# A two-layer relational graph attention kernel: logit columns of W1 with the roles of the operands exchanged, and eight k tiles ahead of the pair loop

## The chip, the cores and the metric

One Trainium2 chip; the kernel uses one of its cores. The metric is the device time of one execution in microseconds (us), the median of the runs. Engines: PE is TensorE, PEld its weight loads, DVE VectorE, ACT ScalarE, POOL GpSimd, SP SyncE (it issues most of the transfers).

## The reference

Two layers of relational graph attention over 1250 nodes, 40000 edges and 3 relations, then a residual sum and a layer norm:

```python
def rgat_conv(x, W, q, k, b, src, dst, etype, heads, out_ch, n_nodes):
    xr = jnp.einsum('nd,rdf->rnf', x, W)
    oi = xr[etype, dst]
    oj = xr[etype, src]
    alpha = jax.nn.leaky_relu(oi @ q + oj @ k, NEG_SLOPE)
    m = jax.ops.segment_max(alpha, dst, num_segments=n_nodes)
    e = jnp.exp(alpha - m[dst])
    z = jax.ops.segment_sum(e, dst, num_segments=n_nodes)
    a = e / (z[dst] + EPS)
    msg = (a[:, :, None] * oj.reshape(-1, heads, out_ch)).reshape(-1, heads * out_ch)
    return jax.ops.segment_sum(msg, dst, num_segments=n_nodes) + b
...
h = jax.nn.elu(rgat_conv(x, W1, q1, k1, b1, src, dst, edge_type, 4, 192, n))
x = _layernorm(x + rgat_conv(h, W2, q2, k2, b2, src, dst, edge_type, 1, 768, n))
```

`x` is 1250 x 768, `W1` and `W2` are 3 x 768 x 768, `q1` and `k1` 768 x 4. All in f32.

## The kernel before, in words

The kernel never forms the attention logits from the transformed features. It multiplies W1 of each relation by the 8 **logit columns** (q1 and k1 side by side, the tile `qv1`), and appends the 3 x 8 = 24 resulting columns (`wqk1`) to the first half of W1, so that the first ten units of the feature transform also give the logits. The edges become a dense count matrix `Ct` (30 source tiles x 1280 destinations), built with one-hot matrices.

This study concerns the first 180 us. In them PE does, in a fixed order written out by hand:

- **k tiles of W1** (18: 3 relations x 6). `wt_transposes(i)` (L880) transposes the six 128x128 blocks of k tile `i` into PSUM; ACT copies them to one of two SBUF buffers, `WT[i % 2]` (`wt_out`, L614, two copies). `wq_product(i)` (L892) then multiplies: each block of `WT` stands in the array (128 columns, a weight load each), and the 8 logit columns move through it, six matmuls of f32, each in two passes. ACT copies the 8 columns out (`wq_out`, L606). A product runs two tiles behind the transposes; `wt_out(i)` waits for product `i - 2`, because it overwrites its buffer.
- **x transposes** (L965): 60 blocks of x, in 18 groups over two PSUM banks, copied out by ACT (L649).
- **edge runs** (L958): after the first 24 x transposes PE waits for the semaphore `runs_in` (a gather issued by POOL, L585), and transposes the edge codes. DVE unpacks them (L1185 to L1196), PE sums a flag (L973), DVE reads it (L1198), and only then does DVE start on the one-hots.
- **the pair loop**: 80 pairs. For each, DVE builds one-hots (L1207, two instructions), PE multiplies them (L984, six bf16 matmuls of 240 columns) and ACT copies the counts out (L659). The one-hots have two buffers: those of pair n wait for PE to be done with pair n - 2. What is left of the k tiles is spread over the first pairs by the tables `WT_AT` (transposes) and `WQ_AT` (products). The steps of the first ten units of the feature transform (L910, `unit1_step`, 60 steps) fill the pairs from `T_AT` on.

The tables are these, with `PRE` the number of k tiles that are done ahead of the loop:

```python
PRE = 10
WT_AT = {3 * (i - PRE): i for i in range(PRE, R * KT)}
WQ_AT = {p + 2: i for p, i in WT_AT.items()}
WQ_AT.update({i: PRE - 2 + i for i in range(2)})
T_AT = max(WT_AT) + 4
```

In each iteration PE does the pair's L984 matmuls, then transposes if the pair stands in `WT_AT`, then a product if it stands in `WQ_AT`, then unit steps. ACT handles what PE did in pair n after it has copied the counts of pair n + 1. After the loop come the other 50 units (L910), the maxima, and then both layers' attention (to the end, 1350 us), which the change doesn't touch.

Of the kernel before, what the change touches and what calls it, by code (L numbers as in the profile page):

```python
# [36 lines left out]
def rgat(nc, x, src, dst, etype, W1, q1, k1, b1, W2, q2, k2, b2, out):  # L37
# [50 lines left out]
    with ExitStack() as ctx:  # L88
# [82 lines left out]

        B0_AT = ARENA - KT * (HF + QC)
# [109 lines left out]
        names = """edi_ready ct_final b0_in x2_hi_ready am_ready ah_ready z_acc ot_act o_tr edges_in x_in qv_in bias_in consts x_zero code_ready code_out ranks row_ready rows_in  # L282
# [49 lines left out]
        PRE = 10  # L332
        WT_AT = {3 * (i - PRE): i for i in range(PRE, R * KT)}
# [20 lines left out]
        NB_X = 3 * KT  # L354

# [238 lines left out]
        def _(act):  # L594
# [6 lines left out]
            def wq_out(i):  # L601

                act.wait_ge(S["wq_done"], i + 1)
                r, kt = i // KT, i % KT
                o = wqk1[:, kt, :].rearrange("p (a r h) -> p a r h", a=2, r=R)[:, :, r, :]
                nc.scalar.activation(o, ps[6 + i % 2][:, 0:2 * H].rearrange("p (a h) -> p a h", a=2), copy).then_inc(S["wq_ready"], 1)  # L606
# [38 lines left out]
            for t0 in range(0, NT, XG):  # L645
                for kt in range(KT):
                    w = min(XG, NT - t0) * P
                    act.wait_ge(S["x_tr"], n + 1)
                    nc.scalar.activation(xT[:, kt, t0 * P:t0 * P + w], ps[n % 2][:, 0:w], copy).then_inc(S["xt_ready"], 1)  # L649
                    n += 1  # L650
# [4 lines left out]
            for pair in range(PAIRS):  # L655
# [7 lines left out]
                if pair - 1 in WQ_AT:  # L663
                    wq_out(WQ_AT[pair - 1])
                for n in steps0(pair - 1):
# [197 lines left out]
        def _(pe):  # L863
# [4 lines left out]
            def wt_transposes(i):  # L868
# [8 lines left out]
                if i == KT + 1:  # L877
                    pe.wait_ge(S["edi_ready"], 1)
                for ft in range(KT):
# [4 lines left out]
            def wq_product(i):  # L884

                pe.wait_ge(S["wt_ready"], i + 1)
                if i >= 2:
                    pe.wait_ge(S["wq_ready"], i - 1)
                else:
                    pe.wait_ge(S["qv_in"], 32)  # L890
                for ft in range(KT):
                    last = mm(ps[6 + i % 2][:, 0:2 * H], WT[i % 2][:, ft * P:(ft + 1) * P], qv1[:, ft, :],  # L892
                              start=ft == 0, stop=ft == KT - 1)
                last.then_inc(S["wq_done"], 1)

            def unit1_step(u, kt):

                b, t = UNITS1[u]
                if kt == 0:
                    if u == 0:  # L900
                        pe.wait_ge(S["b0_in"], 16)
                        pe.wait_ge(S["wq_ready"], R * KT)
# [46 lines left out]
            for t0 in range(0, NT, XG):  # L949
                if t0 == 0:  # L950
                    pe.wait_ge(S["x_in"], 16)
                if t0 == XG:
# [8 lines left out]
                for kt in range(KT):  # L961
                    if n >= 2:
                        pe.wait_ge(S["xt_ready"], n - 1)
# [598 lines left out]
```

## Time and profile before

| | us |
|---|---|
| median of 3 runs | 1352.9 (1347.56 to 1354.49) |
| the profiled execution | 1352.16 |
| its span, first to last instruction | 1350.4 |
| mean granted clock of TensorE | 0.975 |

The clock is given as a share of 2.4 GHz: 1.00 is that, 0.50 is 1.2 GHz, and a value between is a mix of the two over the stretch. Windows are given in us from the start of the span. A multiplication or transposition is timed by the distance from its start to that of the next, in the chain of waits, since matmuls overlap and the timeline's own lengths hold the tail of the last.

### The profile page before, as it was taken

The numbers are of one execution on the slowest core, as the hardware profiler recorded it, in microseconds if no ns is written. First come the engines' busy times: TensorE is split into PE (matmuls) and PEld (weight loads), VectorE is DVE, ScalarE is ACT, GpSimd is POOL, SyncE is SP. The second block draws the span as 40 slices with busy tenths as digits, with TensorE's granted clock in tenths as the row PEclk, the third lists the DMA queues.
The fourth block names the chain that finished last, engine by engine and source line by source line (L and its number), as shares of the span: only waits on it lengthen the run. The fifth ranks groups of instructions, "written<-read, shape, count | busy, mean of one in ns | idle before, by whom it ended". The sixth has DMA issues, their size and how long they took to land.

```text
span 1350.4 us, 19310 instructions
## 1 busy us (share of the span) xinstructions
PE 1295.7 (96%) x7042; PEld 1168.5 (87%) x7042; DVE 1069.7 (79%) x1447; ACT 769.7 (57%) x1291; POOL 6.5 (0%) x21
## 2 busy tenths in 40 slices
PE   7989999999989999999999999999979999999995
PEld 6876665666669999999999999999969999999994
DVE  1579989999939989989989976868736667867874
ACT  3345542322159979979979964238534445555552
POOL 1000000000000000000000000000000000000000
PEclk9689999999999999999999999999999999999997
DMA  9212013111153333333333226964477866677561
GB/s 324 72 71 89 24 43 123 47 49 49 37 203 98 104 98 98 99 97 98 100 94 95 63 66 199 294 217 155 165 228 258 271 219 203 218 238 237 190 208 38
DMA packets 84984, 188.38 MB, mean 140 GB/s; under 512 B 8221, under 2 KB 59230, under 8 KB 84898
## 3 DMA queue, kind: packets, MB, share of 16 engines
q1 hardware_dynamic: 84608, 186.49, 41.8%
q8 instruction: 56, 0.92, 0.3%
q0 software_dynamic: 192, 0.57, 0.1%
q14 instruction: 30, 0.25, 0.1%
q10 hardware_dynamic: 98, 0.16, 0.0%
HBM read 147.59 MB, written 39.61 MB: 139 GB/s over the span
## 4 chain that ended last, share of the span: by engine, by line
PE 79%; DVE 13%; ACT 4%; DMA 2%; issue 2%; SPq 0%; ACTq 0%; DVEq 0%
PE ps L1129 23%; PE ps L1074 23%; PE ps L910 14%; PE ps L933 9%; PE ps L984 4%; DVE arena L1254 2%; PE ps L892 2%; DVE arena L1310 2%; PE ps L880 2%; DMA arena<-in_L_gnn_W 1%; DVE arena L1314 1%; ACT arena L686 1%; ACT arena L687 1%; DVE ps L1382 1%; DVE misc L1264 1%
## 5 line engine op out<-in xcount | busy, mean ns | idle before, releaser
L1074 PE MATMUL ps<-arena 128*128 128x193 f32 x2400 | 398.1, 328 | 1.8 <-DVE arena L1314 1.5
L1074 PEld LDWEIGHTS ps<-arena 128*128 128x128 f32 x2400 | 393.6, 190 | 4.2 <-DVE arena L1314 3.6
L910 PE MATMUL ps<-arena,xT 128*128 128x384 f32 (+1 forms) x720 | 246.2, 490 | 0.2 <-issue 0.2
L686 ACT ACTIVATE arena<-arena,misc 128x640 f32<-128x640 f32 x240 | 197.2, 822 | 30.9 <-DVE arena L1310 23.1
L910 PEld LDWEIGHTS ps<-arena,xT 128*128 128x128 f32 x720 | 131.6, 190 | 78.6 <-issue 2.3
L1310 DVE TENSOR_TENSOR arena<-arena 128x1280 f32<-128x1280 f32 x120 | 178.3, 1486 | 24.8 <-ACT arena L687 23.8
L687 ACT ACTIVATE arena<-arena,misc 128x640 f32<-128x640 f32 x240 | 196.1, 817 | 0.0
L1314 DVE SCALAR_TENSOR_TENSOR arena<-arena,Ct 128x1280 f32<-128x1280 f32 x120 | 179.2, 1493 | 14.0 <-DVE arena L1310 9.4
L1129 PE MATMUL ps<-g_hi,x2a 128*128 128x416 f32 (+1 forms) x540 | 155.4, 357 | 10.2 <-DVE g_lo L1469 8.8
L1254 DVE SCALAR_TENSOR_TENSOR arena<-arena,misc 128x1250 f32<-128x1250 bf16 x108 | 155.7, 1510 | 2.2 <-ACT arena L638 2.2
L1129 PE MATMUL ps<-g_hi,x2b 128*128 128x416 f32 (+1 forms) x540 | 152.2, 351 | 0.0
L831 ACT ACTIVATE g_hi<-arena 128x416 fp32r<-128x416 f32 (+1 forms) x90 | 49.9, 554 | 143.7 <-PE ps L1129 140.4
L1207 DVE TENSOR_TENSOR arena<-misc,arena 128x768 bf16<-128x768 bf16 (+1 forms) x160 | 105.9, 728 | 24.7 <-PE ps L984 23.9
L933 PE MATMUL ps<-w_hi,xt_hi 128*128 128x384 f32 (+1 forms) x360 | 122.2, 339 | 1.0 <-DVE w_lo L1361 1.0
L933 PE MATMUL ps<-w_lo,xt_hi 128*128 128x384 f32 (+1 forms) x360 | 121.8, 338 | 0.0
L933 PE MATMUL ps<-w_hi,xt_lo 128*128 128x384 f32 (+1 forms) x360 | 121.1, 336 | 0.0
L1129 PEld LDWEIGHTS ps<-g_hi,x2a 128*128 128x128 f32 x540 | 103.1, 191 | 12.4 <-issue 11.2
L629 ACT ACTIVATE bb<-ps 128x384 f32<-128x384 f32 x60 | 29.8, 497 | 146.9 <-PE ps L910 145.2
L1129 PEld LDWEIGHTS ps<-g_hi,x2b 128*128 128x128 f32 x540 | 101.3, 188 | 1.0
L1129 PE MATMUL ps<-g_lo,x2a 128*128 128x416 f32 (+1 forms) x270 | 96.2, 356 | 0.0
L1469 DVE TENSOR_TENSOR g_lo<-arena,g_hi 128x416 fp32r<-128x416 f32 (+1 forms) x90 | 53.2, 591 | 54.0 <-ACT g_hi L831 54.0
L1129 PE MATMUL ps<-g_lo,x2b 128*128 128x416 f32 (+1 forms) x270 | 94.6, 350 | 0.0
(172 smaller groups left out, 1479.4 us busy)
## 6 DMA issues: line engine op xcount, KB each, us to landing
x2a<-xr_d SPq DMA_DIRECT2D x41, 768.0 KB, 4.4
x2b<-xr_d SPq DMA_DIRECT2D x41, 768.0 KB, 4.4
arena<-xr_d SPq DMA_DIRECT2D x120, 193.0 KB, 2.4
xr_d<-stg SPq DMA_DIRECT2D x60, 384.0 KB, 3.2
arena<-ab_d SPq DMA_DIRECT2D x12, 1280.0 KB, 6.3
xr_d<-bb SPq DMA_DIRECT2D x60, 193.0 KB, 2.4
arena<-in_L_gnn_W SPq DMA_DIRECT2D x5, 2304.0 KB, 9.6
arena<-in_L_gnn_W SPq DMA_DIRECT2D x7, 1152.0 KB, 6.9
```

The source lines that it names most:

```text
L686: nc.scalar.activation(e1[t % 5][:, h, :], abr[:, r, h, :], ACT.Exp, bias=qk1t[:, t, col + R * H:col + R * H + 1])
L687: last = nc.scalar.activation(e2[t % 2][:, h, :], abr[:, r, 2 + h, :], ACT.Exp, bias=ks1[:, t, col:col + 1])
L910: last = mm(unit1_bank(u)[:, 0:w], xT[:, kt, t * P:(t + 1) * P], v, start=kt == 0, stop=kt == KT - 1)
L933: last = mm(unit_bank(u)[:, 0:w], a[:, t, kt, :], v[b % 2][:, kt, 0:w], start=kt == 0 and n == 0, stop=kt == KT - 1 and n == 2)
L984: last = mm(ps[h][:, c * WM:(c + 1) * WM], ohs[n], ohm[n], start=t == 0, stop=t == RUN - 1)
L1074: last = mm(bank1(g, i)[:, o:o + HD + 1], e1[t % 5][:, h, i * P:(i + 1) * P], xring[t % NX][:, o:o + HD + 1], start=False, stop=True, skip ...
L1129: last = mm(ps[k][:, 0:w], x_, a, start=j == 0 and m == 0, stop=j == RS - 1 and m == 2)
L1207: last = V.tensor_tensor(o[:, h * 2 * RUN:(h + 1) * 2 * RUN, :].rearrange("p n (b a) -> p n b a", a=2), iota[:, :].rearrange("p (b a) -> p ...
L1254: last = V.scalar_tensor_tensor(m[:, h, 0:N], cneg[i % NCN][:, 0:N], k, m[:, h, 0:N], ALU.min, ALU.max)
L1310: V.tensor_tensor(e1[t % 5], e1[t % 5], e2[t % 2], ALU.max).then_inc(S["e2_free"], 1)
L1314: V.scalar_tensor_tensor(e1[t % 5], e1[t % 5], 1.0, cc.broadcast_to([P, 2, DH]), ALU.min, ALU.mult).then_inc(S["a_ready"], 1)
L1469: V.tensor_tensor(g_lo[n % NG][:, 0:w], g1[n % NG][:, 0:w], g_hi[n % NG][:, 0:w], ALU.subtract).then_inc(S["a_ready"], 1)
```

## The change

- In `wq_product` the operands change roles: the 8 logit columns stand in the array (a weight load of 8 columns), and 128 columns of `WT` move through it. A product of k tile `kt` gives 8 rows of 128 columns, at bank `6 + kt // 3`; the six products of a relation fill 8 x 768 in banks 6 and 7.
- So the result has to be turned back. Per relation ACT copies the 8 x 768 to a new tile `wqs` (two copies of 384 columns, in `wq_out` at the last k tile), PE transposes it in six blocks (`wq_transposes`), and ACT copies 128 x 48 into `wqk1` (`wq_columns`). The small copy per k tile goes.
- The per-tile wait of a product for `wq_ready` goes; in its place are two waits per relation, at the first and the fourth k tile. The first unit step waits for `wq_ready` at 3.
- `PRE` is 8, and the transposes lie 2.5 pairs apart, not 3. `T_AT` goes from 25 to 26.
- The x transposes go over three PSUM banks, not two. Two waits are new with that: the first of them for `wt_ready` at 6, the transposes of k tile 7 for all x copies (`xt_ready`).

The diff, but for the list of semaphore names, which gains `wqs_ready` and `wq_tr`:

```diff
--- before.py
+++ after.py
@@ -169,6 +169,7 @@
         ohm = [ohm_s[:, i, :] for i in range(NOH)]
         x_sb = Ct[:, :, :].rearrange("p a b -> p (a b)")[:, 0:2 * NT * F].bitcast(F32).rearrange("p (t f) -> p t f", t=NT)
 
+        wqs = take(F)
         B0_AT = ARENA - KT * (HF + QC)
         assert pos[0] <= B0_AT, (pos[0], B0_AT)
         w_b0 = cut(B0_AT, KT * (HF + QC)).rearrange("p (k c) -> p k c", k=KT)
...
@@ -329,8 +330,8 @@
         NST = NG1 * RS
         RING = NX
         PAIRS = NW // 2
-        PRE = 10
-        WT_AT = {3 * (i - PRE): i for i in range(PRE, R * KT)}
+        PRE = 8
+        WT_AT = {5 * (i - PRE) // 2: i for i in range(PRE, R * KT)}
         WQ_AT = {p + 2: i for p, i in WT_AT.items()}
         WQ_AT.update({i: PRE - 2 + i for i in range(2)})
         T_AT = max(WT_AT) + 4
@@ -352,6 +353,7 @@
         HT_OUT_AT = [4, 7, 9]
         XG = 4
         NB_X = 3 * KT
+        XBK = (0, 1, 3)
 
         def bank1(g, i):
 
@@ -600,10 +602,19 @@
 
             def wq_out(i):
 
-                act.wait_ge(S["wq_done"], i + 1)
                 r, kt = i // KT, i % KT
-                o = wqk1[:, kt, :].rearrange("p (a r h) -> p a r h", a=2, r=R)[:, :, r, :]
-                nc.scalar.activation(o, ps[6 + i % 2][:, 0:2 * H].rearrange("p (a h) -> p a h", a=2), copy).then_inc(S["wq_ready"], 1)
+                if kt == KT - 1:
+                    act.wait_ge(S["wq_done"], i + 1)
+                    for b in range(2):
+                        last = nc.scalar.activation(wqs[0:2 * H, b * HF:(b + 1) * HF], ps[6 + b][0:2 * H, 0:HF], copy)
+                    last.then_inc(S["wqs_ready"], 1)
+                if kt == 1 and r:
+                    wq_columns(r - 1)
+
+            def wq_columns(r):
+                act.wait_ge(S["wq_tr"], r + 1)
+                o = wqk1.rearrange("p k (a r h) -> p r k a h", a=2, r=R)[:, r]
+                nc.scalar.activation(o, ps[7][:, HF:HF + KT * 2 * H].rearrange("p (k a h) -> p k a h", k=KT, a=2), copy).then_inc(S["wq_ready"], 1)
 
             def wt_out(i):
 
@@ -646,7 +657,7 @@
                 for kt in range(KT):
                     w = min(XG, NT - t0) * P
                     act.wait_ge(S["x_tr"], n + 1)
-                    nc.scalar.activation(xT[:, kt, t0 * P:t0 * P + w], ps[n % 2][:, 0:w], copy).then_inc(S["xt_ready"], 1)
+                    nc.scalar.activation(xT[:, kt, t0 * P:t0 * P + w], ps[XBK[n % 3]][:, 0:w], copy).then_inc(S["xt_ready"], 1)
                     n += 1
             for i in range(KT, PRE):
                 wt_out(i)
@@ -662,6 +673,8 @@
                     wt_out(WT_AT[pair - 1])
                 if pair - 1 in WQ_AT:
                     wq_out(WQ_AT[pair - 1])
+                if pair - 1 == max(WQ_AT) + 1:
+                    wq_columns(R - 1)
                 for n in steps0(pair - 1):
                     if n % KT == KT - 1:
                         transform_out(n // KT)
@@ -876,6 +889,7 @@
                     pe.wait_ge(S["wt_ready"], i - 1)
                 if i == KT + 1:
                     pe.wait_ge(S["edi_ready"], 1)
+                    pe.wait_ge(S["xt_ready"], NB_X)
                 for ft in range(KT):
                     last = nc.tensor.transpose(ps[wt_bank(i) + ft // 3][:, (ft % 3) * P:(ft % 3 + 1) * P],
                                                weights(r)[:, kt, ft * P:(ft + 1) * P], ident[:, :])
@@ -883,15 +897,27 @@
 
             def wq_product(i):
 
+                r, kt = i // KT, i % KT
                 pe.wait_ge(S["wt_ready"], i + 1)
-                if i >= 2:
-                    pe.wait_ge(S["wq_ready"], i - 1)
-                else:
+                if i == 0:
                     pe.wait_ge(S["qv_in"], 32)
+                if r and kt == 0:
+                    pe.wait_ge(S["wqs_ready"], r)
+                if r and kt == 3:
+                    pe.wait_ge(S["wq_ready"], r)
                 for ft in range(KT):
-                    last = mm(ps[6 + i % 2][:, 0:2 * H], WT[i % 2][:, ft * P:(ft + 1) * P], qv1[:, ft, :],
+                    last = mm(ps[6 + kt // 3][0:2 * H, kt % 3 * P:(kt % 3 + 1) * P], qv1[:, ft, :], WT[i % 2][:, ft * P:(ft + 1) * P],
                               start=ft == 0, stop=ft == KT - 1)
                 last.then_inc(S["wq_done"], 1)
+                if r and kt == 1:
+                    wq_transposes(r - 1)
+
+            def wq_transposes(r):
+
+                pe.wait_ge(S["wqs_ready"], r + 1)
+                for kt in range(KT):
+                    last = nc.tensor.transpose(ps[7][:, HF + kt * 2 * H:HF + (kt + 1) * 2 * H], wqs[0:2 * H, kt * P:(kt + 1) * P], ident[0:2 * H, 0:2 * H])
+                last.then_inc(S["wq_tr"], 1)
 
             def unit1_step(u, kt):
 
@@ -899,7 +925,7 @@
                 if kt == 0:
                     if u == 0:
                         pe.wait_ge(S["b0_in"], 16)
-                        pe.wait_ge(S["wq_ready"], R * KT)
+                        pe.wait_ge(S["wq_ready"], R)
                         pe.wait_ge(S["wt_ready"], R * KT)
                     elif t == 0:
                         pe.wait_ge(*landed(R + b // 2))
@@ -949,6 +975,7 @@
             for t0 in range(0, NT, XG):
                 if t0 == 0:
                     pe.wait_ge(S["x_in"], 16)
+                    pe.wait_ge(S["wt_ready"], KT)
                 if t0 == XG:
 
                     pe.wait_ge(S["runs_in"], 32)
@@ -959,10 +986,10 @@
                     last.then_inc(S["run_tr"], 1)
                     pe.wait_ge(S["x_rest"], 32)
                 for kt in range(KT):
-                    if n >= 2:
-                        pe.wait_ge(S["xt_ready"], n - 1)
+                    if n >= 3:
+                        pe.wait_ge(S["xt_ready"], n - 2)
                     for t in range(t0, min(t0 + XG, NT)):
-                        last = nc.tensor.transpose(ps[n % 2][:, (t - t0) * P:(t - t0 + 1) * P], x_sb[:, t, kt * P:(kt + 1) * P], ident[:, :])
+                        last = nc.tensor.transpose(ps[XBK[n % 3]][:, (t - t0) * P:(t - t0 + 1) * P], x_sb[:, t, kt * P:(kt + 1) * P], ident[:, :])
                     last.then_inc(S["x_tr"], 1)
                     n += 1
             for i in range(KT, PRE):
@@ -987,6 +1014,8 @@
                     wt_transposes(WT_AT[pair])
                 if pair in WQ_AT:
                     wq_product(WQ_AT[pair])
+                if pair == max(WQ_AT) + 1:
+                    wq_transposes(R - 1)
                 for n in steps0(pair):
                     unit1_step(n // KT, n % KT)
```

How the rows of PE stand. L880, L892, L965, L973 and L984 are L894, L909, L992, L1000 and L1011 of the changed kernel; L919 is the new transposes. The numbers behind a name are the shape of the output.

PE before, from the last x transposes into the first pairs:

```order
L965 MATMUL ps<-ident,Ct 128x128 x36
L880 MATMUL ps<-ident,arena 128x128 x6
L892 MATMUL ps<-misc,bb 128x8 x6
L880 MATMUL ps<-ident,arena 128x128 x6
L892 MATMUL ps<-misc,bb 128x8 x6
L880 MATMUL ps<-ident,arena 128x128 x6
L892 MATMUL ps<-misc,bb 128x8 x6
L880 MATMUL ps<-ident,arena 128x128 x6
L892 MATMUL ps<-misc,bb 128x8 x6
L973 MATMUL ps<-onesf,small 1x1
L984 MATMUL ps<-arena 128x240 x6
```

PE of the change, over the same place:

```order
L992 MATMUL ps<-ident,Ct 128x128 x36
L894 MATMUL ps<-ident,arena 128x128 x6
L909 MATMUL ps<-bb,misc 8x128 x6
L894 MATMUL ps<-ident,arena 128x128 x6
L909 MATMUL ps<-bb,misc 8x128 x6
L1000 MATMUL ps<-onesf,small 1x1
L1011 MATMUL ps<-arena 128x240 x6
L894 MATMUL ps<-ident,arena 128x128 x6
L909 MATMUL ps<-bb,misc 8x128 x6
L1011 MATMUL ps<-arena 128x240 x6
L909 MATMUL ps<-bb,misc 8x128 x6
L919 MATMUL ps<-ident,arena 128x8 x6
```

Two k tiles have moved from ahead of the flag sum into the loop, and the first turning back stands in the second pair.

PE before, the last pairs ahead of the unit steps (L910):

```order
L984 MATMUL ps<-arena 128x240 x12
L892 MATMUL ps<-misc,bb 128x8 x6
L984 MATMUL ps<-arena 128x240 x6
L880 MATMUL ps<-ident,arena 128x128 x6
L984 MATMUL ps<-arena 128x240 x12
L892 MATMUL ps<-misc,bb 128x8 x6
L984 MATMUL ps<-arena 128x240 x12
L910 MATMUL ps<-arena,xT 128x408
```

PE of the change, over the same place (L936 is L910):

```order
L894 MATMUL ps<-ident,arena 128x128 x6
L909 MATMUL ps<-bb,misc 8x128 x6
L1011 MATMUL ps<-arena 128x240 x12
L909 MATMUL ps<-bb,misc 8x128 x6
L1011 MATMUL ps<-arena 128x240 x6
L919 MATMUL ps<-ident,arena 128x8 x6
L1011 MATMUL ps<-arena 128x240 x6
L936 MATMUL ps<-arena,xT 128x408
```

The last turning back stands one pair ahead of the first unit step, which needs its result.

## Rows read from the trace of the kernel before

**Rows 1.** Page: the granted clock in 40 slices of 33.8 us, tenths of 2.4 GHz.

```profile
PEclk9689999999999999999999999999999999999997
```

**Rows 2.** Windows: stretch and length; PE, PEld, DVE, ACT, POOL busy (instructions); clock; DMA; GB/s.

```profile
50.93:106.52 55.59, 51.00 (x325) 44.18 (x325) 33.91 (x52) 21.99 (x77) 0.20 (x4) 0.72 0.13 44
```

**Rows 3.** Timeline of PE (start, length) around the start of the pair loop.

```profile
26.85 5.09 PE L965 MATMUL ps<-ident,Ct 128*128 128x128 f32 x24
31.78 0.58 PE L958 MATMUL ps<-ident,arena 80*128 80x80 f32 x6
...
38.76 0.82 PE L880 MATMUL ps<-ident,arena 128*128 128x128 f32 x6
...
48.42 0.19 PE L973 MATMUL ps<-onesf,small 128*1 128x1 f32 x2
50.93 0.36 PE L984 MATMUL ps<-arena 128*128 128x240 bf16 x1 [2.32 <-DVE arena L1207]
```

**Rows 4.** Timeline of DVE over the same stretch.

```profile
32.40 0.66 DVE L1185 CAST arena<-ps 128x480 int32<-128x480 f32 x1 [9.46 <-PE ps L958]
...
43.17 0.65 DVE L1196 TENSOR_REDUCE small<-arena 128x1 f32<-128x480 f32 x1
48.65 0.15 DVE L1198 CAST smalli<-ps 1x1 uint32<-1x1 f32 x1 [4.83 <-PE ps L973]
```

**Rows 5.** Timeline of POOL: the second gather of edge runs.

```profile
24.42 0.91 POOL L585 DMA_INDIRECT arena<-code_d,smalli  x1 [0.30 <-issue]
```

**Rows 6.** The line of that gather (L585): time from issue to landing.

```profile
DMA to landing us min/median/max: 6.5/6.5/6.5
```

**Rows 7.** Chain of waits (start, length): a k tile and a pair, at either clock.

```profile
24.64 2.36 PE ps L892 x12
...
40.82 0.71 PE ps L880 x6
41.53 1.24 PE ps L892 x12
...
44.76 1.37 PE ps L880 x6
...
55.93 1.21 PE ps L984 x6
```

**Rows 8.** Timeline of all engines: three pairs of the loop at full clock.

```profile
80.69 0.78 PE L984 MATMUL ps<-arena 128*128 128x240 bf16 x6
...
81.30 0.82 PE L880 MATMUL ps<-ident,arena 128*128 128x128 f32 x6
...
83.23 0.79 PE L984 MATMUL ps<-arena 128*128 128x240 bf16 x6 [0.50 <-DVE arena L1207]
83.29 0.88 ACT L614 ACTIVATE bb<-ps 128x384 f32<-128x384 f32 x2
84.06 0.63 ACT L659 ACTIVATE Ct<-ps 128x240 uint16<-128x240 f32 x2
...
84.22 1.59 PE L892 MATMUL ps<-misc,bb 128*128 128x8 f32 x12 [0.19 <-ACT bb L614]
...
85.66 1.36 PE L984 MATMUL ps<-arena 128*128 128x240 bf16 x6
```

**Rows 9.** Groups of instructions, 50.93 to 106.52: busy, mean ns | idle before, releaser.

```profile
L1207 DVE TENSOR_TENSOR arena<-misc,arena 128x768 bf16<-128x768 bf16 (+1 forms) x52 | 35.0, 728 | 21.7 <-PE ps L984 21.7
```

**Rows 10.** Chain of waits from the loop's unit steps on.

```profile
108.24 0.69 PE ps L910 x2
...
118.72 0.69 PE ps L910 x2
120.03 1.38 PE ps L910 x4
122.02 0.69 PE ps L910 x2
...
180.37 69.75 PE ps L910 x216
```

More of the change, by code:

```diff
@@ L280, in rgat @@
         BANK2 = (4, 5, 6, 3)
-        names = """edi_ready ct_final b0_in x2_hi_ready am_ready ah_ready z_acc ot_act o_tr edges_in x_in qv_in bias_in consts x_zero code_ready code_out ranks row_ready rows_in
+        names = """wqs_ready wq_tr edi_ready ct_final b0_in x2_hi_ready am_ready ah_ready z_acc ot_act o_tr edges_in x_in qv_in bias_in consts x_zero code_ready code_out ranks row_ready rows_in
         off_ready runs_in run_tr flag_sum flag_tot flag_ready x_tr xt_ready wt_tr wt_ready wq_done wq_ready
```

## The prediction

> **What bounds the kernel now.** I read the clock of the page first. It is near full speed everywhere but in the second to fourth of the forty slices, up to about 135 us [rows 1]. The change lies in that part, and what comes behind it keeps its instructions, so the question is only when the part ends. In the windows, the first 25 pairs of the loop, 50.93 to 106.52, ran at a mean clock of 0.72 [rows 2]: 0.50 for 56% of the stretch, 1.00 for the rest, since (1 - 0.72) / 0.5 = 0.56.
>
> The groups of that stretch show who waits. DVE's one-hots are busy for 35.0 us and idle for 21.7 us, behind PE [rows 9]. PE works for 51.0 of 55.6 us [rows 2]. **PE at half clock is the bound** there. From 107 us on a pair with a unit step takes 120.03 - 118.72 = 1.31 us [rows 10], one-hots and PE both close to full; so DVE can do a pair in 1.31 us, and 27 pairs in 35, far less than PE takes here.
>
> The chain of waits gives the price at each clock [rows 7]. Six transposes take 1.37 us at 1.2 GHz and 0.71 at 2.4. A product takes 2.36 and 1.24, although only 8 columns move: it is six matmuls in two passes, each with a weight load. A pair takes 1.21 us, and at full clock 81.30 - 80.69 = 0.61 [rows 8].
>
> What PE did before its clock changed: 24 x transposes, 128 columns each, took 4.93 us from 26.85 on, 0.206 us each. After more transposes and nothing else, six took 0.82 us with their tail at 38.76 [rows 3]. Then it alternated transposes and products with 8 moving columns, never idle, and the clock fell: 1.24 us for a product at 41.53, 1.37 for transposes at 44.76 [rows 7].
>
> The start of the loop hangs on two chains. The gather lands at 24.42 + 6.5 = 30.92 [rows 5, 6]; PE gets to it at 31.78 [rows 3]. DVE then works from 32.40 to 43.17 + 0.65 = 43.82, and waits 4.83 us for PE [rows 4], which still has two more k tiles to do and comes to the flag sum at 48.42 [rows 3]. The first pair starts 2.51 us later, at 50.93.
>
> **The change part by part.**
>
> *Products turned.* Per k tile 12 passes now move 128 columns. The trace has no f32 matmul of 128 columns that isn't a transpose. Nearest above are the units of 384 columns, 69.75 / 216 = 0.323 us a pass [rows 10], so 0.1077 for 128, and 1.29 us a product at full clock, 2.58 at half. The upper end is the transposes' 0.71 / 6 = 0.118 a pass, 1.42 us. I take 1.29, since those units also have two passes. In PE time this part gains nothing: 1.24 becomes 1.29. Whatever it gains must come from the clock.
>
> *The clock.* The new product moves as many columns, without a pause, as the x transposes that stood before the rise, and the old one stood before each fall. I take it that the clock stays at 1.00 once it has risen. What speaks against it is the second rival.
>
> *Start of the loop.* With `PRE` 8 two k tiles fall in before the flag sum, and 2 x (0.71 + 1.29) = 4.0 us come back in the loop. PE gets to the gather early and waits: 30.92. The run transposes take 32.40 - 31.78 = 0.62 us, so DVE starts at 31.54 and its 11.42 us end at 42.96. PE meanwhile: x transposes 6.4 us (32.40 to 38.76), two k tiles 4.0, and up to 0.5 for the new wait for the last x copy, together 42.4. So DVE is last now, by little. The third bank for x saves short waits for ACT's copies: costed at nothing, under DVE's unpacking. The new wait for `wt_ready` is also free, the copy being a product old. The first pair starts at 42.96 + 2.51 = 45.5: **5.4 us earlier**. Ends: 3.6 if PE stays at half clock up to the gather (four products of +0.22 each, so 32.7, not 30.9), and 5.4, as the gather's landing is not moved.
>
> *Pairs 0 to 26*, up to the end of the first unit step of pair 26. Before: 50.93 to 108.24 + 0.69 = 108.93 [rows 10], 58.0 us. Now, at full clock: 27 pairs x 0.61 = 16.5; 10 transposes x 0.71 = 7.1; 12 products x 1.29 = 15.5; 3 turnings back, 1.9; one step 0.69. Together 41.7 us. A turning back is six weight loads of 128 columns, one pass: half of an old product, 0.62 us; ends 0.42 (the six run transposes, 31.78 to 32.20) and 1.24.
> To this come waits. The three pairs from 80.69 to 85.66 took 4.97 us at full clock [rows 8], with 3 x 0.61 + 0.71 + 1.24 = 3.78 of work, so 0.40 us a pair are waits, for one-hots (0.50) and for ACT's `WT` copy (0.19). With 1.54 us of work a pair, not 1.26, DVE is less often late: I take 0.33, or 8.9 us, ends 0.25 and 0.40 (6.8 and 10.8).
> At the end of the chain of columns PE waits for ACT twice. In pair 25 ACT has to copy the counts (0.63) and then twice 384 columns (0.88) before the last turning back, and in pair 26 the counts and the columns before the unit step. That is 1.5 and about 0.8 us, of which the 0.33 above holds a part: 1.6 us added, ends 0 and 2.3. The other five waits of the new scheme are for copies that ACT has done a pair or more before: nothing; if ACT were late they would cost one copy each, 0.9 us.
> PE stands idle ahead of the first pair, so the clock may be low there: 5 us at half clock cost 2.5, ends 0 and 2.5, taken as 1.2.
> Sum 41.7 + 8.9 + 1.6 + 1.2 = 53.4 us against 58.0: **4.6 us less**.
>
> *ACT.* It loses 18 copies of 8 columns and gains 6 of 384 and 3 of 48; it waits most of the stretch, so nothing. *SP.* The loads of W1 behind `wq_done` start earlier, one ahead of the loop and the third after the last product, ahead of units that come after 180 us; nothing waits for them now.
>
> *Unit steps.* 60 steps over 54 pairs, not 55: one more pair has two steps. Such a pair takes 122.02 - 120.03 = 1.99 us, not 1.31 [rows 10]: **0.7 us more**.
>
> **Sum:** -5.4 - 4.6 + 0.7 = -9.3 us. From 180.37 on [rows 10] all is as before. The profiled execution took 1352.2 us, 0.7 under the median, so 1343. With the ends of the terms the case reaches from 1339 to 1347.
>
> **The rivals.**
>
> *The clock is low up to the loop* (the gain ahead of the loop goes). If the clock doesn't rise over the k tiles ahead of the gather, or falls in the wait for it, x transposes and the two k tiles are done at 1.2 GHz: 32.7 + 0.6, 36 transposes x 0.206 = 7.4, two k tiles x (1.37 + 2.58) = 7.9. PE comes to the flag sum at 48.6, and the loop starts at 51.1. The sum is then +0.2 - 4.6 + 0.7 = -3.7: 1348.5. Against it: the clock rose within those very transposes before [rows 3]. The Trainium skill, page TensorE: Matmul & The Clock Gate, Part 4, says of transposes that the full clock "doesn't engage" for them; by that rule this stretch would stay slow. The trace disagrees: the rise came after a stretch of nothing but transposes. Chance 0.15.
>
> *The clock in the loop stays as it was*: slower than before. Only 8 of the array's 128 columns hold weights in the new product; if that leaves the clock as low as the old product did, the added work is all loss. At half clock the 27 pairs cost 32.7 + 13.7 + 31.0 + 3.5 + 1.4 = 82.3 us, with the 1.6 us wait 83.9, against 52.2 at full clock. With the old share of 0.56 at half clock: 52.2 + 0.56 x 31.7 = 70.0, 12.0 more than before; the start gains 3.6 only; the steps cost 0.7. That is +9.1: 1361. It is no gain from a share of 0.27 on, and slower by 0.5% from 0.49 on; wholly at half clock it would be 1375. For it: no row shows a matmul with so few stationary columns. Against it: the clock fell only in stretches with products of 8 moving columns. Chance 0.15.
>
> *DVE takes over*: if every product is hidden, the 27 pairs can't fall under DVE's 35 us, which the sum doesn't reach; this rival only moves the wait per pair, in the bounds above.
>
> **How the numbers follow.** A measurement of this kernel can tell about 0.5%, 6.8 us: faster means under 1346.1, slower over 1359.7. Forecast 0.70, first rival 0.15, second 0.15. Of the forecast's case 0.60 lies under 1346.1 and 0.10 above; the first rival is no change; of the second 0.11 is over 1359.7. So faster 0.60, same 0.29, slower 0.11. The range 1339 to 1357 holds the forecast's case and the first rival, and leaves out most of the second (0.13) and 0.06 below.
>
> **What would show it.** Right: clock above 0.9 over the first 25 pairs; the first pair at 45 to 46 us, released by DVE; a product 1.3 us from start to start; the first unit step some 54 us after the first pair; the long row of units starting near 171 us. Wrong: a clock near 0.7 in the loop (second rival), a first pair at 50 us released by PE (first rival), or pairs of over 2 us at full clock, which would be waits for ACT that I costed at nothing.

## The result, and the profile after

| | before | changed |
|---|---|---|
| median of 20 runs, us | 1350.6 (1346.6 to 1354.5) | 1347.0 (1345.2 to 1348.9) |
| the profiled execution | 1352.2 | 1348.3 |
| its span | 1350.4 | 1346.5 |
| mean granted clock | 0.975 | 0.984 |

The ratio is 0.9975, with a 95% interval of 0.9964 to 0.9986: 3.6 us faster, which is real and under the 0.5% that the prediction called a change. It forecast -9.3 us. The median of the three runs of before that were known then (1352.9), and its profiled execution, lay on the slow side of the kernel's spread.

Where the time went, from the two traces, in us. The stretches join without a gap, and the last two columns are differences to before.

| stretch | before | changed | forecast | measured |
|---|---|---|---|---|
| up to the first pair | 50.93 | 47.06 | -5.4 | -3.9 |
| from there to the end of pair 26's unit step | 58.00 | 55.12 | -4.6 | -2.9 |
| from there to the end of the pair loop | 71.44 | 73.70 | +0.7 | +2.3 |
| the rest of the span | 1170.03 | 1170.62 | 0 | +0.6 |

The span is 3.9 us shorter. The rest of the span has the same instructions in every kernel here, and took from 1168.0 (experiment 1) to 1171.8 us in the profiles.

The page, and windows of the changed kernel (length; busy time of PE, PEld, DVE, ACT and POOL; clock; DMA share; GB/s):

```profile
span 1346.5 us, 19324 instructions
...
PEclk9899999999999999999999999999989999999997
```

```profile
47.06:52.00 4.94, 4.93 (x30) 3.68 (x30) 2.57 (x4) 0.63 (x2) 0.00 (x0) 0.65 0.95 381
47.06:102.18 55.12, 46.74 (x388) 35.90 (x389) 37.37 (x56) 25.44 (x81) 0.20 (x4) 0.97 0.28 103
...
101.16:105.68 4.52, 4.52 (x17) 2.79 (x18) 2.22 (x4) 0.63 (x2) 0.00 (x0) 0.62 0.76 307
```

The clock's first digits read 9, 8, 9, where they read 9, 6, 8 [rows 1]. Ahead of 25 us the granted clock reads 1.00 in both kernels, also where a product took 2.36 us; there the lengths tell the clock. The clock over the pairs is 0.97, where it was 0.72 [rows 2]: **the mechanism did what was forecast**. Two stretches are not at full clock, the first pairs (0.65) and the first unit steps (0.62).

The timeline of PE (start, length) up to the third pair, and DVE's and POOL's rows that answer to [rows 4] and [rows 5]:

```profile
13.30 1.48 PE L909 MATMUL ps<-bb,misc 128*8 128x128 f32 x12
...
31.88 1.06 PE L985 MATMUL ps<-ident,arena 80*128 80x80 f32 x6 [6.40 <-DMA arena<-code_d,smalli]
32.73 6.96 PE L992 MATMUL ps<-ident,Ct 128*128 128x128 f32 x36
...
47.06 1.23 PE L1011 MATMUL ps<-arena 128*128 128x240 bf16 x6 [2.32 <-DVE arena L1236]
...
51.45 0.79 PE L1011 MATMUL ps<-arena 128*128 128x240 bf16 x6
52.17 1.48 PE L909 MATMUL ps<-bb,misc 128*8 128x128 f32 x12
53.58 0.54 PE L919 MATMUL ps<-ident,arena 8*128 8x8 f32 x6
54.05 0.79 PE L1011 MATMUL ps<-arena 128*128 128x240 bf16 x6
54.67 0.82 PE L894 MATMUL ps<-ident,arena 128*128 128x128 f32 x6
```

```profile
32.98 0.66 DVE L1214 CAST arena<-ps 128x480 int32<-128x480 f32 x1 [9.35 <-PE ps L985]
...
43.76 0.65 DVE L1225 TENSOR_REDUCE small<-arena 128x1 f32<-128x480 f32 x1
```

```profile
25.11 0.91 POOL L587 DMA_INDIRECT arena<-code_d,smalli  x1 [0.30 <-issue]
```

From the first product on, at 13.30, the clock is up (it takes 1.4 us, and 2.36 before), and PE is through with the early x transposes long before the gather. Then it stands idle for 6.40 us, and the six run transposes take 32.73 - 31.88 = 0.85 us, not the 0.42 of before. DVE starts at 32.98, and is the last to finish ahead of the loop, at 43.76 + 0.65 = 44.41. That part went as forecast, 1.45 us late. In the loop, a product takes 53.58 - 52.17 = 1.41 us, and the pair ahead of it 52.17 - 51.45 = 0.72, where the pair ahead of transposes takes 54.67 - 54.05 = 0.62 (starts, from the timeline).

The timeline of ACT and PE at one of five waits of one kind in the loop, and the chain of waits (start, length) at the last turning back:

```profile
56.83 1.40 PE L1011 MATMUL ps<-arena 128*128 128x240 bf16 x12
...
58.17 0.88 ACT L625 ACTIVATE bb<-ps 128x384 f32<-128x384 f32 x2
58.91 0.67 ACT L670 ACTIVATE Ct<-ps 128x240 uint16<-128x240 f32 x2
...
59.11 1.48 PE L909 MATMUL ps<-bb,misc 128*8 128x128 f32 x12 [0.87 <-ACT bb L625]
60.52 0.52 PEld L1011 LDWEIGHTS ps<-arena 128*128 128x128 bf16 x6 [0.22 <-DVE arena L1236]
...
61.15 0.82 PE L894 MATMUL ps<-ident,arena 128*128 128x128 f32 x6
```

```profile
97.63 0.63 ACT Ct L670 x2
98.26 0.73 ACT arena L609 x2
99.03 0.54 PE ps L919 x6
99.57 0.72 PE ps L1011 x6
100.29 0.87 issue
101.16 1.02 PE ps L936 x2
102.18 1.20 PE ps L1011 x6
103.38 1.37 PE ps L936 x2
104.76 0.93 PE ps L1011 x6
```

First fence: the product at 59.11 waits 0.87 us for ACT's `WT` copy, which came behind the counts of the pair before. Second: the chain leaves PE twice, for ACT's counts and its copies of 384 columns (PE idle for 1.44 us by the timeline), and for 0.87 us ahead of the first unit step, in which ACT copies counts and the last columns. That step then takes 1.02 us and the next 1.37, in place of 0.69, and the two pairs 1.20 and 0.93, in place of 0.61. The loop ends at 175.88, by the chain of waits; it was 180.37 [rows 10]:

```profile
175.88 71.04 PE ps L936 x220
```

### The profile page after: what moved, and what is told of

Read it like the earlier page. It is cut to its first block, busy times and chain, and to the rows that moved or that the text cites. A ratio compares the mean times of both kernels' runs of the same rounds, so it can differ in the third digit from the quotient of the medians.

```text
span 1346.5 us, 19324 instructions
## 1 busy us (share of the span) xinstructions
PE 1279.8 (95%) x7060; PEld 1147.0 (85%) x7060; DVE 1069.8 (79%) x1447; ACT 769.5 (57%) x1282; POOL 6.5 (0%) x21
## 4 chain that ended last, share of the span: by engine, by line
PE 76%; DVE 14%; ACT 4%; DMA 3%; issue 2%; SPq 0%; DVEq 0%; POOL 0%; ACTq 0%
PE ps L1158 23%; PE ps L1103 23%; PE ps L936 14%; PE ps L959 9%; PE ps L1011 4%; DVE arena L1283 2%; DVE arena L1339 2%; DVE arena L1343 1%; PE ps L909 1%; ACT arena L699 1%; DMA arena<-in_L_gnn_W 1%; DMA arena<-code_d,smalli 1%; ACT arena L700 1%; DVE ps L1411 1%; DVE misc L1293 1%
## 5 line engine op out<-in xcount | busy, mean ns | idle before, releaser
L936 PE MATMUL ps<-arena,xT 128*128 128x384 f32 (+1 forms) x720 | 246.8, 491 | 0.9 <-issue 0.9
L936 PEld LDWEIGHTS ps<-arena,xT 128*128 128x128 f32 x720 | 131.9, 191 | 79.6 <-issue 3.2
L1158 PE MATMUL ps<-g_hi,x2a 128*128 128x416 f32 (+1 forms) x540 | 155.3, 357 | 10.5 <-DVE g_lo L1498 9.1
```

The source lines that it names most:

```text
L936: last = mm(unit1_bank(u)[:, 0:w], xT[:, kt, t * P:(t + 1) * P], v, start=kt == 0, stop=kt == KT - 1)
L1158: last = mm(ps[k][:, 0:w], x_, a, start=j == 0 and m == 0, stop=j == RS - 1 and m == 2)
```

## The experiments

All figures are medians, with the ratio to the kernel before, run beside it on the same chip, and its 95% interval. The kernel before had medians from 1349.9 to 1352.6 us in these groups of runs, the two ends on one chip. So neither medians nor ratios of different groups tell less than some 2 to 3 us, and the end of the pair loop in the profiles is given too.

**1. Moved columns without changing the roles.**

```diff
-                    last = mm(ps[6 + i % 2][:, 0:2 * H], WT[i % 2][:, ft * P:(ft + 1) * P], qv1[:, ft, :],
+                    last = mm(ps[6 + i % 2][:, 0:P], WT[i % 2][:, ft * P:(ft + 1) * P], qv1[:, ft, :].unsqueeze(1).broadcast_to([P, P // (2 * H), 2 * H]),
```

Expected:

> The kernel before, with one edit: the 8 logit columns move 16 times over (128 moving columns by a stride of 0), W1's blocks still standing in the array. Output the same, no turning back, ten k tiles ahead of the loop. Theory (the moved columns hold the clock): a product costs about 1.3 to 1.4 us at full clock, the clock over the 25 pairs after the loop's start is above 0.9, PE comes to the flag sum at about 46 us, and the pair loop ends 5 to 8 us earlier than before (180.4 us): 1343 to 1346 us. Rival (few standing columns, or the new order, made the gain): clock near 0.7 as before, and since each product is no shorter, 1350 to 1354 us.

Measured: 1338.5 us, 0.9905 (0.9882 to 0.9927). Its window over the pairs up to the first unit step, and three rows of PE's timeline:

```profile
50.71:95.36 44.65, 39.53 (x324) 34.59 (x325) 33.82 (x52) 21.99 (x77) 0.20 (x4) 0.96 0.18 66
```

```profile
54.97 0.78 PE L984 MATMUL ps<-arena 128*128 128x240 bf16 x6
55.59 1.51 PE L892 MATMUL ps<-misc,bb 128*128 128x128 f32 x12
56.93 0.78 PE L984 MATMUL ps<-arena 128*128 128x240 bf16 x6
```

The clock is 0.96. A product takes 56.93 - 55.59 = 1.34 us, and the pair ahead of it 55.59 - 54.97 = 0.62. The pair loop ends at 169.21, 11.2 us earlier than before; the expectation was 5 to 8, too low. Ahead of the loop it was wrong the other way: PE came to the flag sum at 48.20 and not at 46, since behind the wait for the gather the run transposes and the first x transposes ran at half clock, and the loop starts only 0.2 us earlier. All but that is gained in the loop. One line, with no new tile, copy or wait, gains three to four times what the change does. It is the number of moved columns that the clock followed here: 8 of them before, 128 now, with the same weights in the array.

**2. The order alone.**

```diff
-        PRE = 10
-        WT_AT = {3 * (i - PRE): i for i in range(PRE, R * KT)}
+        PRE = 8
+        WT_AT = {5 * (i - PRE) // 2: i for i in range(PRE, R * KT)}
```

Expected:

> The kernel before with PRE 8 and transposes 2.5 pairs apart alone, old product. Theory: two k tiles at low clock only change their place; the start of the loop comes 3 to 4 us earlier, the pairs up to the unit steps take 4 to 6 us longer, clock 0.7: 1350 to 1353 us. Rival (PRE 8 made the gain): 1347 us, as the changed kernel.

Measured: 1351.0 us, 1.0003 (0.9987 to 1.0019).

```profile
46.29:106.18 59.89, 55.60 (x367) 49.45 (x368) 35.80 (x54) 23.99 (x84) 0.20 (x4) 0.73 0.21 79
```

The loop starts at 46.29 and the first unit step at 106.18: 4.6 us earlier and 0.3 earlier. The clock over it is 0.73, and nearly all that was gained ahead of the loop is given back up to there, as expected. The loop ends at 179.31, 1.1 us earlier than before.

**3. The new product with the old order** (the two lines of experiment 2 undone in the changed kernel). Expected:

> The changed kernel with PRE 10 and transposes 3 pairs apart, that is the new product and the turning back alone. Theory: clock above 0.9 in the loop; two k tiles of 2.2 us each lie ahead of the flag sum again, so the loop starts near 49 us and not at 47.1, and has 4.4 us less work in it, of which about half is hidden by waits: 1346 to 1348 us, within 1 us of the changed kernel. Rival (PRE 8 made the gain): 1350 us.

Measured: 1345.4 us, 0.9958 (0.9944 to 0.9972). The interval overlaps the changed kernel's, 0.9964 to 0.9986; the loop ends at 174.42, 1.5 us earlier than in the changed kernel, and the clock from 52.71 to 110.00 is 0.97. So the order isn't the source of the gain; whether it costs something the runs don't tell. The expectation (1346 to 1348) was 0.6 us too high. That the loop would start near 49 us was wrong: it started at 52.71, since the product of the tenth k tile, now ahead of the loop, waits 1.03 us for the copies of the relation before, and the turning back lies ahead of the flag sum too.

**4. Products three pairs behind.**

```diff
-        WQ_AT = {p + 2: i for p, i in WT_AT.items()}
+        WQ_AT = {p + 3: i for p, i in WT_AT.items()}
...
-        T_AT = max(WT_AT) + 4
+        T_AT = max(WT_AT) + 5
```

Expected:

> The changed kernel with each product 3 pairs behind its transposes, not 2, and the unit steps one pair later. Theory (the wait of 0.87 us for ACT's WT copy in five of the products is on the path): those waits go, 4 us less, and one more pair without unit steps adds 0.7: 1343 to 1344.5 us. Rival (the one-hots come late in their place, DVE being two pairs ahead at most): the waits turn into waits for DVE, 1346.5 to 1348 us.

Measured: 1341.4 us, 0.9929 (0.9907 to 0.9952), 5.6 us less than the changed kernel and below the expected 1343 to 1344.5. The five waits of 0.87 us are gone from the list of waits. The two at the last turning back are still there (1.44 and 0.87), but in this profile the unit steps behind them run at full clock. The loop ends at 169.47, 6.4 us earlier than in the changed kernel: 4.1 of that lie ahead of the first unit step (97.06 for 101.16). Of the other 2.3, 0.6 are the pair that now lies ahead of it, and 1.7 are the clock behind it.

**5. Zeros in PE's idle time at the last turning back.**

```diff
+            def fill(n):
+
+                for _ in range(n):
+                    mm(ps[5][:, :], zm[:, 0:P], zm[:, :], start=True, stop=True)
...
                 if pair == max(WQ_AT) + 1:
+                    fill(6)
                     wq_transposes(R - 1)
+                if pair == T_AT:
+                    fill(4)
```

Expected:

> The changed kernel with extra matmuls of zeros (bf16, 512 columns, into a bank that is free there) where PE waits for the last turning back: six in pair 25, four in pair 26 ahead of its unit step. They compute nothing that is used. Theory (the two waits of 1.44 and 0.87 us let the clock fall to 0.50 for some 4 us of full work behind them): the clock stays at 1.00 from 96 to 106 us, the waits stay as long, and the loop ends 1.5 to 2 us earlier: 1345 to 1345.5 us. Rival (the fall there has nothing to do with the waits): no change or 1 us slower, 1347 to 1348.

Measured: 1346.2 us, 0.9973 (0.9959 to 0.9987). The windows of the first pairs and of the first unit steps, and its rows at the turning back:

```profile
47.30:52.50 5.20, 5.20 (x24) 3.44 (x24) 2.56 (x4) 0.63 (x2) 0.00 (x0) 0.50 0.80 317
101.16:105.68 4.52, 4.51 (x26) 2.62 (x24) 2.89 (x5) 1.80 (x7) 0.00 (x0) 1.00 1.01 406
```

```profile
98.63 1.46 PE L918 MATMUL ps<-zm 128*128 128x512 bf16 x6
...
102.36 0.92 PE L941 MATMUL ps<-arena,xT 128*128 128x408 f32 x2
```

Behind the waits the clock is 1.00, where it was 0.62, and from the first unit step to the end of the loop it takes 175.40 - 102.36 = 73.04 us, not 175.88 - 101.16 = 74.72: 1.7 less, as expected. But the first pairs ran 5.2 us at 0.50 in this execution and not 3.5, so the loop ends only 0.5 us earlier. The intervals can't tell the whole from the changed kernel, and the median is above the expected 1345 to 1345.5.

The 1.7 us aren't shown to be the filling's. With the same two waits and no filling, the clock fell behind them in three profiles (the changed kernel, experiments 3 and 6) and stayed at full in two (experiments 4 and 8; in experiment 8 this part takes 73.04 us too). With the filling it was full in both profiles (this one and experiment 7's). That fits the theory and is too few to exclude chance.

**6. Zeros ahead of the loop.**

```diff
+                    fill(20)
                     pe.wait_ge(S["runs_in"], 32)
...
             pe.sem_inc(S["c_done"], 2)
+            pe.wait_ge(S["wt_ready"], PRE)
+            fill(7)
             pe.wait_ge(S["flag_ready"], 1)
```

Expected:

> The changed kernel with extra matmuls of zeros in the two idle stretches of PE ahead of the loop: 20 in the wait for the gather, 7 between the flag sum and the first pair. Theory (idle PE lets the clock fall there): run transposes in 0.4 us and not 0.85, DVE's start 0.4 us earlier, and pairs 0 and 1 at full clock, 1.7 us less from the first pair to the second's end: 2 us in all, 1345 us. Rival: the clock there is chance, 1347.

Measured: 1346.8 us, 0.9979 (0.9963 to 0.9994): again nothing in the whole, as the rival said. In its place the clock was up. The run transposes take 0.48 us, the loop starts at 46.86, and the first unit step comes at 99.82, 1.3 us earlier. Then that step and the next run at half clock (1.70 and 1.37 us), and the loop ends at 175.24.

**7. Both fillings.** Expected:

> The changed kernel with both fillings of idle PE time, ahead of the loop and at the last turning back. Theory (each alone gained its 1.5 to 2 us in its own place, but a stretch left unfilled lost some of it again): clock 1.00 from 44 us to 106 us, the loop starts at 46.9 and ends near 173.5 us: 1344 to 1344.5 us. Rival (the fillings are worth nothing to the whole): 1346 to 1347 us.

Measured: 1344.8 us, 0.9944 (0.9925 to 0.9964); the loop ends at 172.67, 3.2 us earlier. Neither alone differs from the changed kernel in these medians; both together are 2 us below it, and the intervals just touch, so that this isn't shown. The median is in the expected range, but the clock is not: in this profile the first two pairs were not all at full clock (a pair of 1.16 us and transposes of 1.32), so the filling doesn't secure it.

**8. 128 standing columns in the changed kernel.** The 8 columns and the 120 behind them in memory stand in the array; the added rows of the output aren't read. The main line of the edit (the others give `qv_at` and put zeros behind the last columns):

```diff
-                    last = mm(ps[6 + kt // 3][0:2 * H, kt % 3 * P:(kt % 3 + 1) * P], qv1[:, ft, :], WT[i % 2][:, ft * P:(ft + 1) * P],
+                    last = mm(ps[6 + kt // 3][:, kt % 3 * P:(kt % 3 + 1) * P], misc[:, qv_at + ft * 2 * H:qv_at + ft * 2 * H + P], WT[i % 2][:, ft * P:(ft + 1) * P],
```

Expected:

> The changed kernel, but 128 columns stand in the array in each product (the 8 logit columns and the 120 that follow them in memory); the rows that this adds to the output aren't read. All else is as in the changed kernel, the turning back too. Theory (8 standing columns make the product dearer than 128): a product takes 1.34 us from start to start, not 1.41, and what stands ahead of it 0.1 less (0.65 for transposes, not 0.75; 0.62 for a pair, not 0.72), so 12 x 0.17 = 2 us less in the loop: 1344.5 to 1345.5 us. Rival (it is the longer output or the turned roles that cost): 1347 us.

Measured: 1346.2 us, 0.9961 (0.9941 to 0.9981), between the expectation and the rival; PE's timeline:

```profile
51.19 0.78 PE L1013 MATMUL ps<-arena 128*128 128x240 bf16 x6
51.81 1.51 PE L911 MATMUL ps<-bb,misc 128*128 128x128 f32 x12
...
54.34 0.82 PE L896 MATMUL ps<-ident,arena 128*128 128x128 f32 x6
55.00 1.50 PE L911 MATMUL ps<-bb,misc 128*128 128x128 f32 x12
56.34 1.39 PE L1013 MATMUL ps<-arena 128*128 128x240 bf16 x12
```

The pair ahead of a product takes 0.62 us (51.19 to 51.81), transposes 0.66 (54.34 to 55.00), and the product 56.34 - 55.00 = 1.34. So the price lay in the 8 standing columns: 0.17 us a product, or 0.07 where the product waits for ACT anyway, as five of the twelve do. The ratio moves the right way, by 0.0014 or 1.9 us, but the intervals overlap; shown is the price per product, not its share of the whole. The loop ends at 173.21, 2.7 us earlier than in the changed kernel, but only 1.0 of that lies ahead of the first unit step. The rest is the clock behind it: in the chain of waits the wait of 0.87 us is there, and the step and the pair behind it are at full clock all the same.

```profile
99.30 0.87 issue
100.17 0.92 PE ps L938 x2
101.09 0.61 PE ps L1013 x6
101.71 0.69 PE ps L938 x2
```

**9. What the order is worth at full clock.** Experiment 1 with experiment 2's order, with experiment 4's products, and with both:

> The kernel with 128 moving columns and W1 standing, PRE 8 and transposes 2.5 pairs apart, products two pairs behind. It tells what PRE 8 is worth at full clock without the products being later. Theory (with products two pairs behind, PRE 8 brings five waits of 0.87 us for ACT's WT copy, as in the changed kernel, which eat the 4 us that the earlier start gains): 1338 to 1339.5 us, as with PRE 10 (1338.5). Rival (PRE 8 is worth 4 us wherever the clock is up): 1334.5 us.

> The kernel with 128 moving columns and W1 standing (1338.5 us) and each product 3 pairs behind its transposes, the unit steps one pair later. Theory: its waits for ACT's WT copy in the loop, up to 0.4 us each in six products, go, 2 us less, and 0.7 is added for one more pair with two steps: 1337 us. Rival (waits for ACT turn into waits for the one-hots): 1338.5 to 1339.5 us.

> The same with PRE 8 and the transposes 2.5 pairs apart. Theory: the loop starts 4 us earlier (46.5 us, DVE's flag in place of PE's two k tiles) and takes the 4 us of work back in pairs that are already bound by PE, 0.7 more for one more pair with two steps: 1337 to 1338 us, no better than PRE 10. Rival (at full clock the two k tiles are hidden behind the one-hots in the loop): 1334 us.

| version of experiment 1 | products 2 pairs behind | 3 pairs behind |
|---|---|---|
| ten k tiles ahead | 1338.5, 0.9905 (0.9882 to 0.9927) | 1339.5, 0.9928 (0.9910 to 0.9947) |
| eight | 1338.9, 0.9901 (0.9882 to 0.9921) | 1334.6, 0.9888 (0.9870 to 0.9907) |

In the profiles the loop ends at 169.21 (experiment 1), 168.47 (products later), 167.39 (the order) and 164.55 (both). Neither edit alone changes the medians beyond their noise. Both together are 4 to 5 us faster by the medians, and 4.7 by the end of the loop against experiment 1. By the ratios it is 5.4 us against the products alone, with intervals that don't meet, but only 2.3 against experiment 1, where they overlap. The waits of the version with ten tiles and products three behind:

```profile
PE ps L984 <- DVE arena L1207: 9.9, 8, 2.3
```

It has 9.9 us of waits for one-hots, where experiment 1 has 5.2: the waits for ACT turned into waits for DVE, as that expectation's rival said. With eight tiles ahead and products two behind, PE waits five times 0.87 us for ACT, 4.4 us in all, about what the earlier start (46.61 for 50.71) had gained, as expected. With both, the loop starts at 47.61 and the window to 92.36 is nearly full of work, 42.58 of 44.75 us:

```profile
47.61:92.36 44.75, 42.58 (x373) 39.85 (x374) 36.50 (x56) 24.72 (x86) 0.20 (x4) 0.96 0.29 104
```

Here the expectation (1337 to 1338) was wrong and its rival near: the two k tiles go into time in which PE had waited for one-hots, and of 9.9 us of such waits 4.5 are left (both with the 2.3 ahead of the first pair).

**10. The fastest version with the filling ahead of the loop**, beside the same version without it on the same chip.

> The fastest version so far (128 moving columns with W1 standing, PRE 8, products three pairs behind: 1334.6 us) with the filling of PE's idle time ahead of the loop. Theory (the clock falls in the wait for the gather and ahead of the first pair): x transposes and first pairs at full clock, loop start 0.5 to 1 us earlier, the first three pairs 1.5 us shorter: 1332.5 to 1333.5 us. Rival (the low clock there is hidden behind DVE's unpacking and one-hots): 1334.5 us.

> The fastest version so far again, unchanged, beside the one with fillings on the same chip: 1333.5 to 1335.5 us by every theory.

Measured: 1332.8 us, 0.9865 (0.9842 to 0.9888), and 1334.6, 0.9882 (0.9860 to 0.9904). The windows from 25 to 50 us, with the filling and without:

```profile
25.00:50.00 25.00, 20.19 (x143) 14.49 (x142) 15.29 (x26) 8.97 (x24) 0.96 (x2) 1.00 0.61 219
```

```profile
25.00:50.00 25.00, 15.47 (x96) 13.08 (x97) 15.01 (x25) 8.08 (x20) 1.06 (x2) 0.73 0.56 197
```

The clock goes from 0.73 to 1.00, the loop starts at 46.05 and not 46.80, and ends at 161.35 and not 163.60. The medians say 1.8 us, with overlapping intervals. In the two profiles the spans are 1333.1 and 1332.3 all the same: the part behind the loop took 1171.8 and 1168.7 us. That part, which no edit touches, differs by 3 us from profile to profile, more than the filling gains. In front of it the filling's profile is 2.25 us shorter.

## Why the prediction was right or wrong

The span's forecast missed by 5.4 us: 1.5 ahead of the loop, 1.7 in the pairs up to the first unit step, 1.6 behind it, and 0.6 in the part that no edit touches.

**What bounds the kernel: right.** PE at half clock was the bound of the first 25 pairs. Experiment 1 keeps everything but the moved columns and ends the loop 11.2 us earlier.

**The clock over the pairs: right.** 0.97, against 0.72, and 0.97 with the old order too (experiment 3). The second rival, a clock as low as before with a result near 1361, didn't occur: 8 standing columns don't keep the clock low.

**The product's price: the step that failed.** "I take 1.29, since those units also have two passes." It is 1.41, and what stands ahead of it takes 0.10 more (0.72 for 0.62), unless the product waits: 1.51 in all. In the loop that is 12 x 0.12 and, for the seven products that don't wait, 7 x 0.10: 2.1 us, the largest single term of the miss. The upper end that the text names, the transposes' 0.118 us a pass, was right for the product itself; the rest no row of before could show. Scaling down from 384 columns gave 0.05 too little, since with 128 standing columns the product takes 1.34; the 8 standing columns, which the sum put at nothing, cost the other 0.07 to 0.17 (experiments 1 and 8). "In PE time this part gains nothing: 1.24 becomes 1.29" was too mild: it loses 0.17 to 0.27 us a product, 2.7 in the loop, and 1.51 against 1.24 also in the stretches ahead of it.

**The waits of the loop: about right.** Forecast 8.9 + 1.6 = 10.5 us; PE stood idle for 55.12 - 46.74 = 8.4 us. The forecast's 0.40 us a pair also held the tail of the last matmul ahead of each wait, which the windows count as busy: a pair takes 0.78 ahead of a wait and 0.62 else (the two pairs at 56.83 take 1.40), and 11 waits make that 1.8. The like of the 10.5 is 10.2. The waits had another make than I took: five of 0.87 us for `WT` copies, which I had costed at nothing unless ACT were late, make 4.4 of them. I had asked for ACT's lateness in the new waits and not in the old one, which 2.5 pairs of distance bring behind the counts. The trace of before had such long waits already, of which I read only the short one of [rows 8]:

```profile
90.77 1.51 PE L892 MATMUL ps<-misc,bb 128*128 128x8 f32 x12 [0.87 <-ACT bb L614]
```

Experiment 4 took the five away: in its profile the first unit step comes 4.1 us earlier, with one more pair ahead of it.

**The small terms up to the first unit step.** Turnings back took 0.47 us, not 0.62, 0.15 x 3 = 0.5 us less. Transposes took 0.66 (61.15 to 61.80 in the timeline), not 0.71, ten of them 0.5 less. Low clock in the first pairs: 4.94 us at 0.65 are 3.5 at half clock, 1.7 us and not 1.2, 0.5 more. The first unit step at low clock: 0.3 more. With the 2.1 of the products and 0.3 less of waits this gives 1.6 of the 1.7 us missing in this stretch.

**The start of the loop: right in mechanism, 1.5 us short.** DVE was last, as worked out. The gather came later: issued at 25.11 and not 24.42, since the first gather's data came 0.7 us later (DVE went on at 21.53, not 20.84), and its own data 0.3 us later still. I had held the landing for fixed. It isn't: in the other profiles PE got to the run transposes between 31.08 and 32.16, in the changed kernel at 31.88, so this part may be the execution's and not the change's. And behind PE's idle time of 6.40 us the clock was low for the run transposes, 0.4 us; with that time filled they took 0.48 us (experiment 6). The first rival (low clock up to the loop, start at 51.1) was right in that and wrong in its price, since the clock was back at 1.00 by the k tiles. From 31.88 to 39.53 PE did nothing but transposes, and the clock read 0.50 up to 37.00 and 1.00 from there to 39.50. The Trainium skill, page TensorE: Matmul & The Clock Gate, Part 4, says that the full clock "doesn't engage" for transposes; this trace disagrees, as the one before the change did.

**Behind the first unit step: missed.** I had costed the two waits at the last turning back and not a low clock behind them: 4.5 us at 0.62. By the rows from 102.18 on (1.20, 1.37 and 0.93 for 0.61, 0.69 and 0.61) that is 1.6 us more. Where the clock is full this part takes 73.04 us and not 74.72, with the filling (experiment 5) and, in experiment 8's profile, without. That the waits brought the fall is likely and not shown. The 0.7 us for one more pair with two steps is in the trace (six such pairs, not five). Together that is the 2.3.

**The base.** The sum went against an execution of 1352.2 us. The median of 20 runs is 1350.6, so the same sum would have given 1341, further off still: the slow base hid 1.6 us of the miss.

**The order.** The 5.4 us of the start and the 4.0 us that the two k tiles cost in the loop stood in one sum, and I didn't price the order apart from the product. Experiments 2, 3 and 9 do: worth nothing with the old product, nothing that the intervals tell with the new one, and nothing with 128 moved columns and products two behind.

## What to carry to other kernels

When a small product runs at half clock, first try to move more columns through the same weights, with a stride of 0 and the excess unread: it costs a line and 0.1 us a product here, where turning the roles costs copies, a turning back and waits of its own. When you price an engine's idle time, look at the clock behind it too, not at its length alone: here it was low behind the wait for the gather in the changed kernel, and behind the last turning back in some profiles. In a loop that is bound by three engines in turn, two edits that give next to nothing each can give 4 to 5 us together, so try them as a table.

## What the runs showed of the hardware

- With 8 standing and 128 moving f32 columns a product of six matmuls takes 1.41 us and delays what stands ahead by 0.10; with 128 standing it takes 1.34 and delays nothing (experiments 1 and 8). The product with the smaller weight load was the dearer one.
- The clock differs from execution to execution, over stretches with the same instructions. In the profile of experiment 2 the old products ran at full clock from 11.9 us on (1.26 us each, in the very order that took 2.36 before). So few moved columns don't always bring the low clock, and the full clock of the changed kernel from 13.30 on need not be the change's. The spread over 20 runs was 8 us for the kernel before and 3.7 for the changed one, whose loop is nearly all at full clock in its profile.
